# A second gathered column of every eighth slot, fetched row by row from ScalarE's queue

## The chip, the cores and the metric

One core of a Trainium2 chip runs the whole program. The metric is the device time of one execution in microseconds (us), as the median of several runs. Engines are called by the names of the profile: PE is TensorE, PEld its weight loads, DVE is VectorE, ACT is ScalarE, POOL is GpSimd, SP is SyncE.

## The reference

The input is x with 8 images, 64 channels, 256 x 256 pixels, in float32. Two layers follow each other, each added to its input after a group norm:

```python
x = x + spectral(gn(x), weights1, weights2)     # 2-D cosine transform, 32 low modes mixed, back
x = x + attention(gn(x), Wq, bq, Wk, bk, Wv, bv, Wo, bo)

# attention, R = 4 samples for each pixel
Q, K, V = 1x1 convolutions of gn(x)
off = 1x1 convolution of Q                      # 2 numbers for each sample
rx = int(clip(gx + off[:, :, 0], 0, 255)); ry = int(clip(gy + off[:, :, 1], 0, 255))
Kg, Vg = K and V at pixel ry * 256 + rx         # a gather by data
out = sum over r of sigmoid(<Q, Kg[r]> / 8) * Vg[r]
```

Every pixel of every image fetches four rows of K and V, at places that are known only when the offsets are.

## The kernel before

The program is software-pipelined over the 8 images. While image b is in its attention, image b+1 goes through its spectral layer. The attention of an image has 128 slots; a slot (its number is G over all images, 1024 in all) is 512 pixels, laid on 128 partitions with 4 pixels each, so it needs 16 gathered columns: one column is 128 rows of 512 bytes (64 numbers of K and 64 of V of one pixel) from the table `kv_rows` in HBM into the tile `rows`. Eight slots make a turn, and u is the place in the turn; u = 7 is called `LAST`. A quarter of an image's attention is 32 slots, and the spectral work beside it differs by quarter: row transforms (`slot_a`), mode mixing (`slot_b`), back transform (`slot_c`), key/value rows (`slot_d`). The last image has nothing beside it.

Who does what in a slot:

- POOL issues one indirect DMA for each column (line 509), 16 in a slot and 15 in a `LAST` slot. The landing buffers are a ring of four, and a fifth one for `LAST` slots alone.
- DVE works out the positions of slot G+1 (`front`), does the slot's share of spectral work, adds the result of slot G-2 (`finish`), and then attends to slot G-1: a product with q (L909), its sum (L913), after the sigmoid a product with V (L915), and its sum `ysum` (L918).
- ACT copies q of slot G+1 out of PSUM (`qs`), does its share of spectral work (`prepare`), copies q of slot G-1 back into PSUM (`ps_a<-qs`) and takes the sigmoid (L1096). In `slot_d` its share are four copies of key/value rows from PSUM to SBUF (`kvs<-ps_b`) and the DMA that stores them (L1067).
- SP issues loads and stores, and fetches the sixteenth column of each `LAST` slot itself: the 128 positions of this column are worked out a turn ahead (`early_front`), transposed into one partition (`idxt`), and in the slots u = 1 to 7 SP reads 18 or 19 of them into registers with one TENSOR_LOAD (L361) and issues one 512-byte DMA for each (L366). It is `take_rows`, and `HELPED` is the number of columns that POOL keeps.

Each engine runs its own instruction list in the order written; semaphores tie them together. In the list of ACT, what stands between `qs` of slot G+1 and `ps_a<-qs` of slot G-1 delays the attention of slot G-1.

Of the kernel before, what the change touches and what calls it, by code (L numbers as in the profile page):

```python
# [40 lines left out]
P = 128  # L41
# [15 lines left out]
KV = 2 * C  # L57
QO = C + 2 * R
LAST = TURN - 1
HELPED = NG - 1  # L60
EARLY = J - 1
SPREAD = TURN - 1


C_DR = 0
# [83 lines left out]
    return 2 * turns + u // RR + 1 if v < RR - 1 else turns + 1  # L149


def cut(i):

    return P * i // SPREAD


def is_end(s):
# [21 lines left out]
def spectral_conv_and_sampled_attention(nc, x, w1, w2, Wq, bq, Wk, bk, Wv, bv, Wo, bo, consts, out):  # L179
    ctx = ExitStack()  # L180
    with ctx:
# [45 lines left out]
        pose = sb("pose", [P, 2, 1])  # L227
        posei = sb("posei", [P, 2, 1], I32)
        poser = sb("poser", [P, 2, 1])
        abovee = sb("abovee", [P, 2, 1])  # L230
        idxe = sb("idxe", [P, 1])
        idxt = sb("idxt", [1, P], I32)
        prod = sb("prod", [P, NG, C])
        pv = prod
        ysum = sb("ysum", [P, J, C])
# [36 lines left out]
        idx_early = ps_qo[1][0:1, J * QO:J * QO + P]  # L272
# [20 lines left out]
        idxe_ready = sem("idxe_ready")  # L293
        idxt_ready = sem("idxt_ready")
        rows_from_sp = sem("rows_from_sp")
        prod_done = sem("prod_done")
        score_ready = sem("score_ready")
        attn_ready = sem("attn_ready")
# [50 lines left out]
            for k in range(2):  # L349
                eng.wait_ge(kv_stored[k], stored)  # L350

        def take_rows(eng, engine, which, landed, G, u, par):


            if u == 0:
                return
            ready, used = value(eng, (G - u) // TURN + 1), value(eng, G - u)
            lead(eng)
            eng.wait_ge(idxt_ready, ready)
            at_least(eng, pv_done, used)  # L360
            _, picked = nc.values_load_multi_w_load_instructions(  # L361
                idxt[which:which + 1, cut(u - 1):cut(u)], engines=[engine], min_val=0, max_val=H * W - 1,
                skip_runtime_bounds_check_because="the positions are clamped to the image")
            for k, pixel in enumerate(picked):
                p = cut(u - 1) + k
# [378 lines left out]
        def _(dve):  # L744
# [50 lines left out]
            def stage_c(n, s, u):  # L795
                if reached(s, 1):
                    add_planes(n, s - 1, (u - 1) % TURN)

            def statistic(n, phase):

                f = STAT_STEPS * (2 * n + phase)
                dve.wait_ge(bn_done, 2 * SEG * (2 * n + phase + 1))
                v_.tensor_tensor(msq[:, :, :], bnv[:, :, :, 1], bnv[:, :, :, 1], op=ALU.mult).then_inc(stat_step, 1)
                v_.tensor_tensor(st[:, 0:C], bnv[:, :, 0, 1], bnv[:, :, 1, 1], op=ALU.add).then_inc(stat_step, 1)
                v_.tensor_tensor(st[:, C:2 * C], bnv[:, :, 0, 2], bnv[:, :, 1, 2], op=ALU.add).then_inc(stat_step, 1)
                dve.wait_ge(stat_step, f + 3)
# [68 lines left out]
            def early_front(G, s):  # L877


                off = off_early.rearrange("p (r a) -> p r a", a=2)[:, R - 1:R, :]  # L880
# [19 lines left out]
            def attend(G, u):  # L900
# [3 lines left out]
                    dve.wait_ge(gathered[v][k], 16 * columns * buffer_uses(G, u))  # L904
                if u == LAST:
                    dve.wait_ge(rows_from_sp, 16 * P * ((G - LAST) // TURN + 1))
                dve.wait_ge(q_staged, G + 1)
                q_px = q.rearrange("p (j c) -> p j c", j=J).unsqueeze(2).broadcast_to([P, J, R, C])
                v_.tensor_tensor(prod[:, :, :].rearrange("p (j r) c -> p j r c", j=J),  # L909
# [23 lines left out]
            statistic(0, 1)  # L933
            normalisation(0)
            front(0, 0, 0)

            def batch(b, par):
                n = b + 1
# [33 lines left out]
                stage_c(n, SEG, 0)  # L972
                statistic(n, 1)
                normalisation(n)
                slots(dve, lambda s, u: main(3 * SEG + s, u))

            batches(dve, batch)
            finish(B * GROUPS - 2, TURN - 2)
# [5 lines left out]
        def _(act):  # L984
            def copy(o, i):
                return nc.scalar.activation(o, i, ACT.Copy)  # L986

            def keep_rowdct(n, s, u):
                act.wait_ge(rowdct_done, SEG * n + s + 1)
                for i in range(2):  # L990
                    last = copy(T1[:, :, :, bass.ds(2 * s + i, 1)].rearrange("w v k c -> w v (k c)"),
# [18 lines left out]
                copy(V[:, :, :, bass.ds(s, 1)].rearrange("m o h k -> m h (o k)"),  # L1010
                     ps_b[2][0:MODES, 0:P].rearrange("m (h o) -> m h o", h=2)).then_inc(v_written, 1)

            def stage_b(n, s, u):
                if not is_end(s):
                    stage_rows(n, s)
                if reached(s, 2):
                    keep_modes(n, s - 2)
                if reached(s, 1):
                    keep_mixed(n, s - 1)
                if is_end(s):  # L1020
                    keep_modes(n, SEG - 1)
# [22 lines left out]
            def stage_c(n, s, u):  # L1044
                if not is_end(s):
                    stage_channels(n, s, u)
                if reached(s, 2):
                    store_x1(n, s - 2, (u - 2) % TURN)
                if not is_end(s):
# [29 lines left out]
            def front(G, u):  # L1079
# [3 lines left out]
                    act.wait_ge(early_step, 7 * (G // TURN) + 2)  # L1083
                if u == 1:
                    at_least(act, rows_from_sp, 16 * P * ((G - 1) // TURN))
                    copy(idxt[:, :], idx_early).then_inc(idxt_ready, 1)
                at_least(act, q_staged, G - RR + 1)
                copy(qs[:, u % RR, :].rearrange("p (j c) -> p j c", j=J),
                     ps_qo[u % 2][:, 0:QO * J].rearrange("p (j q) -> p j q", j=J)[:, :, 0:C]).then_inc(q_copied, 1)

            def attend(G, u):
                act.wait_ge(q_copied, G + 1)
                at_least(act, pv_done, G)
                copy(q, qs[:, u % RR, :]).then_inc(q_staged, 1)
                act.wait_ge(score_ready, G + 1)
                nc.scalar.activation(attn, score[:, :], ACT.Sigmoid, scale=float(C) ** -0.5)\  # L1096
                    .then_inc(attn_ready, 1)
# [20 lines left out]
            def batch(b, par):  # L1118
# [2 lines left out]
                first = isinstance(b, int) and b == 0  # L1121

                def main(G, u, prepare=None, has_next=True):
                    if has_next:
                        front(G + 1, (u + 1) % TURN)
                    if prepare:
                        prepare()
                    if not isinstance(G, int) or G >= 1:
                        attend(G - 1, (u - 1) % TURN)

                if isinstance(b, int) and b == B - 1:
                    slots(act, lambda s, u: main(G0 + s, u, None, not (isinstance(s, int) and s == GROUPS - 1)),
                          last=True, count=GROUPS)
                    return

                def slot_a(s, u):
                    main(G0 + s, u, lambda: keep_rowdct(n, s, u))

                def slot_b(s, u):
                    main(G0 + SEG + s, u, lambda: stage_b(n, s, u))  # L1140

                def slot_c(s, u):
                    main(G0 + 2 * SEG + s, u, lambda: stage_c(n, s, u))

                def slot_d(s, u):
                    main(G0 + 3 * SEG + s, u, lambda: keep_kv(n, s, u, 1 - par))

                slots(act, slot_a, first=first)
                deviation(n, 0)
# [34 lines left out]
```

## Time and profile before

| what | value |
|---|---|
| time, median of 3 runs | 21104.6 us (21078.45 to 21105.76) |
| time of the profiled execution | 21119.62 us |
| span of its instructions | 21117.7 us |
| busy: POOL / DVE / PE / ACT | 73% / 45% / 41% / 11% |
| granted PE clock, mean | 0.512 |
| POOL's indirect DMAs | 16256 |
| row DMAs issued by SP | 16384 |

The span is the time from the first to the last instruction of the profiled execution. Register, branch and semaphore instructions and the issuing of DMAs don't count as busy; an engine's queue of DMAs has a q behind its name (SPq, ACTq).

### The profile page before, as it was taken

What the parts mean: (1) busy time and instruction counts of PE and PEld (TensorE: products, weight loads), DVE (VectorE), ACT (ScalarE), POOL (GpSimd) and SP (SyncE); (2) the same over time, 40 slices, a digit from 0 to 9 for tenths busy, and PEclk for the clock granted to TensorE, in tenths of its full rate; (3) what the DMA queues carried; (4) which work ended last, traced back from release to release, by engine and by line L of the source; (5) the groups of instructions that cost most, each with busy time, mean ns of one, the idle gap of its engine ahead of it and who ended that gap; (6) DMA issues with size and microseconds to landing.
All of it is one profiled execution on the core that took longest, in us unless ns stands there. A gap on an engine that the chain in (4) does not pass through costs nothing.

```text
span 21117.7 us, 236025 instructions
## 1 busy us (share of the span) xinstructions
PE 8758.8 (41%) x46598; PEld 7972.2 (38%) x46598; DVE 9485.7 (45%) x16627; ACT 2244.6 (11%) x6643; POOL 15380.3 (73%) x16260
## 2 busy tenths in 40 slices
PE   9635353443534434354443534435353453511111
PEld 8634253442534334243343524435243342511111
DVE  2244544445444454445444454444544445444434
ACT  1100010001100011000110001100011000100000
POOL 0477777777777777777777777777777777777777
PEclk9555555555555555555555555555555555555555
DMA  8446353554536545374443744446453564522222
GB/s 163 148 102 120 119 145 110 109 117 125 148 97 113 120 129 142 94 119 117 134 132 97 120 119 137 124 102 117 122 143 111 108 118 120 149 78 66 68 68 64
DMA packets 2162341, 2444.74 MB, mean 116 GB/s; under 512 B 1384976, under 2 KB 1401360, under 8 KB 2161296
## 3 DMA queue, kind: packets, MB, share of 16 engines
q1 hardware_dynamic: 1469072, 965.58, 21.9%
q0 software_dynamic: 520192, 1066.39, 20.0%
q10 hardware_dynamic: 172032, 402.69, 5.2%
q14 instruction: 860, 7.05, 0.1%
q8 instruction: 185, 3.03, 0.1%
HBM read 1896.45 MB, written 536.87 MB: 115 GB/s over the span
## 4 chain that ended last, share of the span: by engine, by line
POOL 72%; issue 23%; PE 3%; POOLq 1%; DMA 0%; ACT 0%; DVE 0%; SPq 0%; ACTq 0%; DVEq 0%
POOL rows L509 72%; PE ps_b L615 1%; PE ps_b L560 1%; PE ps_b L538 1%; POOLq L169 0%; PE ps_b L598 0%; POOLq L176 0%; PE ps_b L547 0%; PE ps_b L588 0%; ACT T1s L986 0%; POOLq L127 0%; PE ps_b L570 0%; DMA x<-x1o 0%; DMA xd<-x 0%; DVE x1o L789 0%
## 5 line engine op out<-in xcount | busy, mean ns | idle before, releaser
L509 POOL DMA_INDIRECT rows<-kv_rows,idx x16256 | 15380.1, 946 | 5724.7 <-issue 4957.8
L664 PE MATMUL ps_y<-cst,ysum 128*64 128x128 f32 x4096 | 1058.1, 414 | 11924.9 <-issue 7096.6
L909 DVE TENSOR_TENSOR prod<-rows,ps_a 128x1024 f32<-128x1024 f32 x1024 | 1250.1, 1221 | 9557.3 <-DMA rows<-kv_rows,idx 6549.4
L664 PEld LDWEIGHTS ps_y<-cst,ysum 128*64 128x64 f32 x4096 | 551.5, 158 | 12180.4 <-issue 12104.9
L643 PE MATMUL ps_qo<-wqo,xg 65*128 65x72 f32 x8192 | 2120.2, 439 | 11.4 <-ACT wqo L986 7.2
L643 PEld LDWEIGHTS ps_qo<-wqo,xg 65*128 65x128 f32 x8192 | 2002.9, 329 | 168.7 <-issue 158.0
L615 PE MATMUL ps_b<-wkv,xd 65*128 65x128 f32 x8192 | 1953.9, 437 | 7.2 <-DMA xd<-x 7.2
L918 DVE TENSOR_REDUCE ysum<-prod 128x256 f32<-128x1024 f32 x1024 | 1930.1, 1885 | 35.0
L615 PEld LDWEIGHTS ps_b<-wkv,xd 65*128 65x128 f32 x8192 | 1934.1, 329 | 18.3 <-issue 9.5
L560 PE MATMUL ps_b<-xds,wm 128*64 128x2 f32 x16384 | 1843.2, 249 | 0.1
L560 PEld LDWEIGHTS ps_b<-xds,wm 128*64 128x64 f32 x16384 | 1822.2, 203 | 49.6 <-issue 49.6
L915 DVE TENSOR_TENSOR prod<-rows,ps_a 128x1024 f32<-128x1024 f32 x1024 | 1251.0, 1222 | 259.4 <-ACT ps_a L1096 258.8
L913 DVE TENSOR_REDUCE score<-prod 128x16 f32<-128x1024 f32 x1024 | 1249.0, 1220 | 35.0
L1096 ACT ACTIVATE ps_a<-score 128x16 f32<-128x16 f32 x1024 | 191.8, 187 | 10068.9 <-DVE score L913 10056.1
L924 DVE TENSOR_TENSOR xg<-ps_y,xg 64x512 f32<-64x512 f32 x1024 | 1087.1, 1062 | 60.9 <-DVE bn L762 50.2
L538 PEld LDWEIGHTS ps_b<-cst,xa 128*128 128x128 f32 x4096 | 901.1, 333 | 29.4 <-issue 17.8
L538 PE MATMUL ps_b<-cst,xa 128*128 128x64 f32 x4096 | 897.6, 415 | 18.9 <-DMA xa<-in_x 18.9
L986 ACT ACTIVATE kvs<-ps_b 128x512 f32<-128x512 f32 (+1 forms) x1280 | 709.7, 554 | 1830.0 <-PE ps_b L615 1447.1
L986 ACT ACTIVATE qs<-ps_qo 128x256 f32<-128x256 f32 x1024 | 390.0, 381 | 3321.8 <-DVE pos L858 2665.5
L789 DVE TENSOR_TENSOR x1o<-ps_b,xa 128x512 f32<-128x512 f32 x512 | 329.5, 685 | 574.1 <-PE ps_b L598 572.5
L598 PE MATMUL ps_b<-kvs,cst 64*128 64x256 f32 x2048 | 543.7, 647 | 6.4 <-DVE x1o L789 5.9
L598 PEld LDWEIGHTS ps_b<-kvs,cst 64*128 64x128 f32 x2048 | 432.1, 323 | 70.8 <-DVE x1o L789 17.1
(89 smaller groups left out, 4884.5 us busy)
## 6 DMA issues: line engine op xcount, KB each, us to landing
xa<-in_x SPq DMA_DIRECT2D x512, 512.0 KB, 4.2
wm<-in_L_conv_weights SPq DMA_DIRECT2D x256, 1024.0 KB
kv_rows<-kvs ACTq DMA_DIRECT2D x256, 1024.0 KB
rows<-kv_rows SPq DMA_DIRECT2D x16384, 0.5 KB
rows<-kv_rows,idx POOLq DMA_INDIRECT x16256
x<-x1o ACTq DMA_DIRECT2D x256, 512.0 KB
xg<-x SPq DMA_DIRECT2D x1024, 128.0 KB, 3.0
xd<-x SPq DMA_DIRECT2D x256, 512.0 KB, 6.4
```

The lines of the kernel that those rows point to most:

```text
L509: nc.gpsimd.indirect_dma_start(out=rows[:, v, k, :], out_offset=None, in_=tab[par], in_offset=bass.IndirectOffsetOnAxis(ap=idx[:, u % RR, ...
L538: last = mm_(T[:, v, i, :], xa[:, u % RP, i, a:a + P], Dr[:, j, :], start=(j == 0), stop=(j == 1))
L560: last = mm_(ps_b[1][0:C, 2 * kw:2 * kw + 2], wm[:, u // 2 % 2, :, MODES * (u % 2) + kw], xds[:, u % 2, kw, :], start=True, stop=True)
L615: last = mm_(ps_b[i % 2][:, KV * j:KV * (j + 1)], px[:, j, :], wkv[:, :], start=True, stop=True)
L643: last = mm_(ps_qo[u % 2][:, QO * j:QO * (j + 1)], px[:, j, :], wqo[:, par, :], start=True, stop=True)
L664: last = nc.tensor.transpose(ps_y[0:C, P * j:P * (j + 1)], ysum[:, j, :], ident)
L909: v_.tensor_tensor(prod[:, :, :].rearrange("p (j r) c -> p j r c", j=J), rows[:, v, :, 0:C].rearrange("p (j r) c -> p j r c", j=J), q_px, ...
L913: v_.tensor_reduce(score[:, :], prod[:, :, :], axis=AX.X, op=ALU.add).then_inc(score_ready, 1)
L915: v_.tensor_tensor(pv[:, :, :], rows[:, v, :, C:KV], attn.unsqueeze(2).broadcast_to([P, NG, C]), op=ALU.mult).then_inc(pv_done, 1)
L918: v_.tensor_reduce(ysum[:, :, :], pv[:, :, :].rearrange("p (j r) c -> p j c r", j=J), axis=AX.X, op=ALU.add)\
L924: v_.tensor_tensor(x1_px, ps_y[0:C, :].rearrange("c (j p) -> c j p", j=J), x1_px, op=ALU.add)\
L986: return nc.scalar.activation(o, i, ACT.Copy)
```

## The change

Two things are changed. POOL keeps 14 columns of a `LAST` slot in place of 15; the freed column is fetched from ACT's queue by `take_rows`, as SP does it for the other, but in four pieces in each of the slots u = 1 to 7: three pieces of 4 or 5 rows before or among the work of `prepare`, and one between the copy of q and the sigmoid. Each piece reads its positions with a TENSOR_LOAD of its own. And the four copies of key/value rows out of PSUM in `slot_d` (and in the same stage before the first attention) go from ACT to DVE, which does them after `front` and before `finish`; ACT keeps the DMA that stores them. The early positions are worked out for two columns at once, and the attention of a `LAST` slot waits for ACT's rows as well.

```diff
-HELPED = NG - 1
+HELPED = NG - 2
+PIECES = 4
-def cut(i):
-    return P * i // SPREAD
+def cut(i, piece=0, pieces=1):
+    a, b = P * i // SPREAD, P * (i + 1) // SPREAD
+    return a + (b - a) * piece // pieces
...
-        idxt = sb("idxt", [1, P], I32)
+        idxt = sb("idxt", [2, P], I32)
...
-        def take_rows(eng, engine, which, landed, G, u, par):
+        def take_rows(eng, engine, which, landed, G, u, par, piece=0, pieces=1):
...
+            if piece == 0:
+                ready, used = value(eng, (G - u) // TURN + 1), value(eng, G - u)
+                lead(eng)
+                eng.wait_ge(idxt_ready, ready)
+                at_least(eng, pv_done, used)
+            a, b = cut(u - 1, piece, pieces), cut(u - 1, piece + 1, pieces)
             _, picked = nc.values_load_multi_w_load_instructions(
-                idxt[which:which + 1, cut(u - 1):cut(u)], engines=[engine], ...
+                idxt[which:which + 1, a:b], engines=[engine], ...
...
# DVE
+            def keep_kv(n, s, u):
+                at_least(dve, kv_stored[u % 2], 16 * (SEG // 2 * n + uses(s, u, 2) - 1))
+                for i in range(4):
+                    dve.wait_ge(kv_ready, GROUPS * n + 4 * s + i + 1)
+                    v_.tensor_copy(kvs[:, u % 2, i, :], ps_b[i % 2][:, :]).then_inc(kv_copied, 1)
...
+                    dve.wait_ge(rows_from_act, 16 * P * ((G - LAST) // TURN + 1))
...
-                slots(dve, lambda s, u: main(3 * SEG + s, u))
+                slots(dve, lambda s, u: main(3 * SEG + s, u, lambda: keep_kv(n, s, u)))
...
# ACT
-            def keep_rowdct(n, s, u):
+            def keep_rowdct(n, s, u, rows_piece=None):
+                if rows_piece:
+                    for i in range(PIECES - 1):
+                        rows_piece(i)
...
-            def stage_b(n, s, u):
+            def stage_b(n, s, u, rows_piece=None):
                 if not is_end(s):
                     stage_rows(n, s)
+                if rows_piece:
+                    rows_piece(0)
                 if reached(s, 2):
                     keep_modes(n, s - 2)
+                if rows_piece:
+                    rows_piece(1)
+                    rows_piece(2)
                 if reached(s, 1):
                     keep_mixed(n, s - 1)
...
             # stage_c likewise: piece 0 after stage_channels, pieces 1 and 2 after store_x1
...
-            def keep_kv(n, s, u, par):
-
-                at_least(act, kv_stored[u % 2], 16 * (SEG // 2 * n + uses(s, u, 2) - 1))
-                for i in range(4):
-                    act.wait_ge(kv_ready, GROUPS * n + 4 * s + i + 1)
-                    copy(kvs[:, u % 2, i, :], ps_b[i % 2][:, :]).then_inc(kv_copied, 1)
+            def keep_kv(n, s, u, par, rows_piece=None):
+                if rows_piece:
+                    for i in range(PIECES - 1):
+                        rows_piece(i)
                 act.wait_ge(kv_copied, GROUPS * n + 4 * s + 4)
...
-            def attend(G, u):
+            def attend(G, u, rows_piece=None):
                 act.wait_ge(q_copied, G + 1)
                 at_least(act, pv_done, G)
                 copy(q, qs[:, u % RR, :]).then_inc(q_staged, 1)
+                if rows_piece:
+                    rows_piece(PIECES - 1)
                 act.wait_ge(score_ready, G + 1)
...
+                    def rows_piece(i):
+                        take_rows(act, mybir.EngineType.Activation, 1, rows_from_act, G, u, par, i, PIECES)
+                table_complete(act, b)
```

## Rows read from the trace of the kernel before

**Rows 1.** The page: busy time by engine, and the chain that ended last.

```profile
PE 8758.8 (41%) x46598; PEld 7972.2 (38%) x46598; DVE 9485.7 (45%) x16627; ACT 2244.6 (11%) x6643; POOL 15380.3 (73%) x16260
...
POOL 72%; issue 23%; PE 3%; POOLq 1%; DMA 0%; ACT 0%; DVE 0%; SPq 0%; ACTq 0%; DVEq 0%
```

**Rows 2.** Waits of POOL, whole span: total us, times, longest us.

```profile
POOL rows L509 <- issue: 4957.8, 16254, 0.3
POOL rows L509 <- DMA kv_rows<-kvs: 766.8, 2, 766.5
```

**Rows 3.** Windows (busy PE, PEld, DVE, ACT, POOL; clock, DMA share, GB/s), two stages.

```profile
1403.00:2039.00 636.00, 361.46 (x2758) 329.69 (x2758) 278.17 (x510) 59.90 (x229) 481.06 (x509) 0.50 0.69 119
...
18573.00:19209.00 636.00, 92.61 (x400) 82.78 (x400) 258.57 (x449) 27.76 (x100) 480.93 (x509) 0.50 0.24 67
```

**Rows 4.** Costliest groups: POOL's gathers (busy us, mean ns, idle before).

```profile
L509 POOL DMA_INDIRECT rows<-kv_rows,idx x16256 | 15380.1, 946 | 5724.7 <-issue 4957.8
```

**Rows 5.** Line L361, four single loads (18, 18, 19, 18 numbers): ns min/median/max.

```profile
L361 SPq TENSOR_LOAD <-idxt x1: 1592/1592/1592, 1889.4 to 1889.4; - x1
...
L361 SPq TENSOR_LOAD <-idxt x1: 4050/4050/4050, 1906.6 to 1906.6; - x1
...
L361 SPq TENSOR_LOAD <-idxt x1: 4253/4253/4253, 1939.4 to 1939.4; - x1
...
L361 SPq TENSOR_LOAD <-idxt x1: 7272/7272/7272, 18264.6 to 18264.6; - x1
```

**Rows 6.** Timeline of SP: one slot's row DMAs (start, duration, count).

```profile
20000.76 7.03 SPq L366 DMA_DIRECT2D rows<-kv_rows  x18
```

**Rows 7.** By line: ACT's store, SP's weight loads, SP's row DMAs, one of them.

```profile
L1067 ACTq DMA_DIRECT2D kv_rows<-kvs x256: 378/382/434, 530.1 to 18542.8; - x128
...
L395 SPq DMA_DIRECT2D wm<-in_L_conv_weights x256: 533/3946/7262, 106.3 to 17226.5; - x128
...
L366 SPq DMA_DIRECT2D rows<-kv_rows x16384: 212/219/4202, 770.7 to 21049.5; - x200
...
L366 SPq DMA_DIRECT2D rows<-kv_rows x1: 930/930/930, 3034.0 to 3034.0; - x1
```

**Rows 8.** Timeline, last image: one attention on DVE and ACT.

```profile
20014.86 1.22 DVE L909 TENSOR_TENSOR prod<-rows,ps_a 128x1024 f32<-128x1024 f32 x1 [11.50 <-DMA rows<-kv_rows,idx]
...
20017.36 0.19 ACT L1096 ACTIVATE ps_a<-score 128x16 f32<-128x16 f32 x1 [15.60 <-DVE score L913]
...
20018.84 1.89 DVE L918 TENSOR_REDUCE ysum<-prod 128x256 f32<-128x1024 f32 x1
...
20020.98 0.38 ACT L986 ACTIVATE qs<-ps_qo 128x256 f32<-128x256 f32 x1 [3.43 <-DVE pos L858]
...
20021.26 0.38 ACT L986 ACTIVATE ps_a<-qs 128x256 f32<-128x256 f32 x1
```

**Rows 9.** Timeline, second, third and fourth quarter: ysum, then the next q copy.

```profile
1569.76 1.89 DVE L918 TENSOR_REDUCE ysum<-prod 128x256 f32<-128x1024 f32 x1
...
1581.07 0.37 ACT L986 ACTIVATE ps_a<-qs 128x256 f32<-128x256 f32 x1
...
2381.94 1.88 DVE L918 TENSOR_REDUCE ysum<-prod 128x256 f32<-128x1024 f32 x1
...
2386.53 0.38 ACT L986 ACTIVATE ps_a<-qs 128x256 f32<-128x256 f32 x1
...
2720.11 1.88 DVE L918 TENSOR_REDUCE ysum<-prod 128x256 f32<-128x1024 f32 x1
...
2731.84 0.39 ACT L986 ACTIVATE ps_a<-qs 128x256 f32<-128x256 f32 x1 [0.64 <-ACT kvs L986]
```

**Rows 10.** Groups by shape: the moved copy, DVE's nearest row, a DVE cast.

```profile
L986 ACT ACTIVATE kvs<-ps_b 128x512 f32<-128x512 f32 x1024 | 611.4, 597 | 1449.6 <-PE ps_b L615 1447.1 <-issue 2.5
...
L789 DVE TENSOR_TENSOR x1o<-ps_b,xa 128x512 f32<-128x512 f32 x512 | 329.5, 685 | 574.1 <-PE ps_b L598 572.5 <-DMA x<-x1o 0.7
...
L864 DVE CAST posi<-pos 128x32 int32<-128x32 f32 x1024 | 207.6, 203 | 35.4
```

More of the change, by code:

```diff
@@ L226, in spectral_conv_and_sampled_attention @@
         xe = sb("xe", [C + 1, GP])
[L227 to L231, printed above, removed]
-        idxt = sb("idxt", [1, P], I32)
+        pose = sb("pose", [P, 2, 2])
+        posei = sb("posei", [P, 2, 2], I32)
+        poser = sb("poser", [P, 2, 2])
+        abovee = sb("abovee", [P, 2, 2])
+        idxe = sb("idxe", [P, 2])
+        idxt = sb("idxt", [2, P], I32)
         prod = sb("prod", [P, NG, C])
@@ L271, in spectral_conv_and_sampled_attention @@
         off_early = ps_qo[0][:, J * QO:J * QO + 2 * R]
-        idx_early = ps_qo[1][0:1, J * QO:J * QO + P]
+        idx_early = ps_qo[1][0:2, J * QO:J * QO + P]
         ps_a = bank("ps_a")
@@ L295, in spectral_conv_and_sampled_attention @@
         rows_from_sp = sem("rows_from_sp")
+        rows_from_act = sem("rows_from_act")
         prod_done = sem("prod_done")
@@ L350, in table_complete @@
                 eng.wait_ge(kv_stored[k], stored)
-        def take_rows(eng, engine, which, landed, G, u, par):
+        def take_rows(eng, engine, which, landed, G, u, par, piece=0, pieces=1):
             if u == 0:
                 return
[L357 to L360, printed above, removed]
+            if piece == 0:
[4 more added lines that the diff above has]
+            a, b = cut(u - 1, piece, pieces), cut(u - 1, piece + 1, pieces)
             _, picked = nc.values_load_multi_w_load_instructions(
-                idxt[which:which + 1, cut(u - 1):cut(u)], engines=[engine], min_val=0, max_val=H * W - 1,
+                idxt[which:which + 1, a:b], engines=[engine], min_val=0, max_val=H * W - 1,
                 skip_runtime_bounds_check_because="the positions are clamped to the image")
             for k, pixel in enumerate(picked):
-                p = cut(u - 1) + k
+                p = a + k
                 eng.dma_start(rows[p:p + 1, RR, HELPED + which, :], tab[par][bass.ds(pixel, 1), :]).then_inc(landed, 16)
@@ L877, in early_front @@
             def early_front(G, s):
-                off = off_early.rearrange("p (r a) -> p r a", a=2)[:, R - 1:R, :]
+                off = off_early.rearrange("p (r a) -> p r a", a=2)[:, R - 2:R, :]
                 done = 7 * (G // TURN)
@@ L935, in _ @@
             front(0, 0, 0)
+            slots(dve, lambda s, u: keep_kv(0, s, u), first=True)
             def batch(b, par):
@@ L1042, in store_x1, with stage_c @@
                     .then_inc(x1_stored[u % 2], 16)
-            def stage_c(n, s, u):
+            def stage_c(n, s, u, rows_piece=None):
                 if not is_end(s):
                     stage_channels(n, s, u)
+                if rows_piece:
+                    rows_piece(0)
                 if reached(s, 2):
                     store_x1(n, s - 2, (u - 2) % TURN)
+                if rows_piece:
+                    rows_piece(1)
+                    rows_piece(2)
                 if not is_end(s):
@@ L1058, in before_c @@
                     at_least(act, kv_stored[k], 16 * (SEG // 2) * n)
-            def keep_kv(n, s, u, par):
-                at_least(act, kv_stored[u % 2], 16 * (SEG // 2 * n + uses(s, u, 2) - 1))
-                for i in range(4):
-                    act.wait_ge(kv_ready, GROUPS * n + 4 * s + i + 1)
-                    copy(kvs[:, u % 2, i, :], ps_b[i % 2][:, :]).then_inc(kv_copied, 1)
+            def keep_kv(n, s, u, par, rows_piece=None):
+                if rows_piece:
+                    for i in range(PIECES - 1):
+                        rows_piece(i)
                 act.wait_ge(kv_copied, GROUPS * n + 4 * s + 4)
@@ L1085, in front @@
                     at_least(act, rows_from_sp, 16 * P * ((G - 1) // TURN))
+                    at_least(act, rows_from_act, 16 * P * ((G - 1) // TURN))
                     copy(idxt[:, :], idx_early).then_inc(idxt_ready, 1)
@@ L1094, in attend @@
                 copy(q, qs[:, u % RR, :]).then_inc(q_staged, 1)
+                if rows_piece:
+                    rows_piece(PIECES - 1)
                 act.wait_ge(score_ready, G + 1)
@@ L1126, in main @@
                     if prepare:
-                        prepare()
+                        prepare(rows_piece)
+                    else:
+                        for i in range(PIECES - 1):
+                            rows_piece(i)
                     if not isinstance(G, int) or G >= 1:
-                        attend(G - 1, (u - 1) % TURN)
+                        attend(G - 1, (u - 1) % TURN, rows_piece)
+                table_complete(act, b)
                 if isinstance(b, int) and b == B - 1:
@@ L1136, in slot_a @@
                 def slot_a(s, u):
-                    main(G0 + s, u, lambda: keep_rowdct(n, s, u))
+                    main(G0 + s, u, lambda rows_piece: keep_rowdct(n, s, u, rows_piece))
                 def slot_b(s, u):
-                    main(G0 + SEG + s, u, lambda: stage_b(n, s, u))
+                    main(G0 + SEG + s, u, lambda rows_piece: stage_b(n, s, u, rows_piece))
                 def slot_c(s, u):
-                    main(G0 + 2 * SEG + s, u, lambda: stage_c(n, s, u))
+                    main(G0 + 2 * SEG + s, u, lambda rows_piece: stage_c(n, s, u, rows_piece))
                 def slot_d(s, u):
-                    main(G0 + 3 * SEG + s, u, lambda: keep_kv(n, s, u, 1 - par))
+                    main(G0 + 3 * SEG + s, u, lambda rows_piece: keep_kv(n, s, u, 1 - par, rows_piece))
                 slots(act, slot_a, first=first)
```

## The prediction

> **What bounds the kernel now.** I read the page first, then POOL's waits, then windows by stage. The chain that ended last is POOL's gathers and the time between them, 72% + 23% of the span, and every other engine is busy for under half of it [rows 1]. The waits say that this chain is never interrupted: one wait of 766.5 us at the start, for the table of the first image, and then 16254 gaps of at most 0.3 us that no engine ended [rows 2]. So a gather costs (15380.1 + 4957.8) / 16256 = 1.251 us from start to start [rows 2, 4]. The windows show the same pace in each stage: 509 gathers in 636 us whether the DMA engines are 69% or 24% busy and whether PE has 361 or 93 us of work [rows 3]. POOL waits neither for positions nor for buffers nor for bandwidth; 767 + 16256 x 1.251 = 21104 us, and some 13 us of last attention behind it, make the span.
>
> **What is removed.** One gather in each of 128 turns: 128 x 1.251 = 160.1 us, all of it on the chain, if nothing else becomes slower than POOL's new pace: a turn of 126 gathers, 157.6 us, or 19.70 us for a mean slot.
>
> **What is added, and where.** The rows go to ACT, which is 11% busy [rows 1]. That share is not the question; the order in ACT's list is. Attention G-1 can't begin before ACT has copied its q, and the next positions, hence the next `qs`, come only after its `ysum`. That is a loop through DVE and ACT, once a slot, in which three pieces now lie, and the fourth lies between the q copy and the sigmoid. I work out the loop for each stage and compare it with 19.70 us.
>
> A piece is a load of 4 or 5 numbers and as many DMAs. SP's 18 rows take 7.03 us, 0.39 us each with the register work between them [rows 6]. A load of 18 numbers took 4.05 us, one of 19 took 4.25 us, so a number costs 0.20 and some 0.40 us are fixed; one load of 18 took only 1.59 us [rows 5]. I take the dearer ones: three pieces (13 or 14 rows) 3 x 0.40 + 13.5 x 0.20 + 13.5 x 0.39 = 9.2 us, the last one (5 rows) 0.40 + 1.0 + 1.95 = 3.4 us.
>
> The last image has nothing else in the loop. Before: `ysum` ends at 20020.73, q is copied at 21.64, 0.9 us later, and the attention itself takes 5.87 us (20014.86 to 20020.73) [rows 8]: with 0.1 us between them a loop of 6.9 us. After: `qs` begins 0.25 us after `ysum`, pieces until 9.45, q copied at 9.8. The sigmoid used to begin 2.50 us after the product, that would be at 12.4; the last piece holds it until 9.45 + 3.4 = 12.85. From sigmoid to the end of `ysum` are 3.37 us: 16.2 us.
>
> The three quarters go the same way [rows 9]:
>
> - Second: before, q is copied 9.8 us after `ysum`, because ACT waits for PE's mixing, a loop of 15.8 us. The pieces fill that wait: 0.25 + 0.6 (its own copies) + 9.2 + about 0.9 = 10.9. With the last piece 10.5 + 3.4 + 3.4 = 17.3 us.
> - Third: 3.1 us before (loop 9.1); 3.1 + 9.2, less 0.7 us of a wait for PE that is now filled, is 11.6; loop 11.2 + 3.4 + 3.4 = 18.0 us.
> - Fourth: 10.2 us before (loop 16.2), set by PE's matmuls of the key/value rows, of which the pieces take the place of ACT's waiting; 10.3 after, loop 9.9 + 3.4 + 3.4 = 16.7 us.
>
> The slot u = 0 has no piece, so a turn is one old loop and seven new ones: 15.0, 17.1, 16.9 and 16.6 us for a mean slot, against 19.70. (The first quarter has one stage copy more than the last image, and lies between.) ACT fits under POOL everywhere; the narrowest margin, 2.6 us in the second quarter, is 2.6 x 8/7 = 3.0 us for a slot with pieces, or 0.16 us for each of its 18.3 rows.
>
> What could a row cost on ACT? No row shows it. Below it is SP's 0.39. Above, ACT's cheapest own DMA takes 0.378 us, though it moves 4 x 128 x 512 numbers [rows 7]; SP's single-row DMA itself takes 0.21 us [rows 7], so 0.18 of its 0.39 lie between, and that makes 0.56, just past break-even. I take 0.39, since it is the same single-row DMA. A load could cost more too: in the fourth quarter one took 7.27 us [rows 5]; 3.2 us more in seven slots of eight give 16.6 + 2.8 = 19.4, still under.
>
> **The copies.** They cost DVE four operations a slot; its nearest row with a 128x512 PSUM operand takes 0.685 us, against ACT's 0.597 [rows 10]. PE hands over a group every 2 us (1024 copies of 0.60 us with 1447 us, 1.4 us each, of waiting for PE), so either engine waits for PE, and DVE waits there for gathers anyway. `finish` now comes some 8 us later, which SP's stores feel and nobody else within a slot. I price them at nothing. The cover is PE's pace; without it they would add 4 x 0.685 = 2.7 us to a loop of 16.7, still under. The wider early positions cost no more instructions: nothing.
>
> One rule speaks against the copies. The trace first: DVE already runs 1024 float32 casts from SBUF to SBUF beside POOL [rows 10], and no gap of POOL is over 0.3 us [rows 2]. The Trainium skill (SBUF — State Buffer, section "SBUF: two separate sides") warns that a float32 `tensor_copy` on DVE can take the port pair that GpSimd needs for writing its descriptors, and so hold up GpSimd's DMAs; it (VectorE: DVE Perf Modes, section "Why PSUM operands drop a tier") also says that an operand in PSUM rules that mode out. By the first rule alone it would be rival three, by the second nothing.
>
> **Sum.** 21117.7 - 160.1 = 20957.6 us of span; the profiled execution's own time is 2 us more than its span, 20959.5. It lies 15 us above the median, so for the median 21104.6 - 160.1 = 20944.5; I say 20945. A difference under 0.2% (42 us) is about what this measurement can't tell from none.
>
> **Rivals.**
>
> 1. *ACT's rows wait behind SP's weight loads* (second quarter). SP and ACT do feel each other: shortly after a store by ACT, a row of SP took 0.93 us in place of 0.21 [rows 7]. SP's weight loads take 3.95 us each, eight a turn [rows 7]. If ACT stood still for all that fall on slots with pieces, 7/8 x 31.6 = 27.6 us, the turn would be 15.8 + 7 x 17.3 + 27.6 = 164.5, 6.9 us over POOL's 157.6; in 28 such turns 194 us are lost, and the time is 21140. With under 20.7 us of it nothing is lost. Against it: SP's loads wait for the mixing (`mixed`), as the q copy does, so they fall behind the first three pieces. The Trainium skill (Perfetto Trace Analysis, section "DMA Instruction — HWDGE (DVE, Sync)") says that the hardware descriptor generator is shared by two sequencers and locked by one DMA until its descriptors are made; that is this rival. Chance 0.09, half of it within 0.2%.
> 2. *ACT becomes the bound* (the other side). From 0.55 us a row the second quarter passes POOL. At 0.79, twice SP's price, each slot with pieces is 7.3 us longer: 21.4 us for a mean slot of the last image, some 23.2 elsewhere; 767 + 896 x 23.2 + 128 x 21.4 + 13 = 24300 us. Just past the point, 1 us over in the quarters beside other work, it is 20945 + 896 = 21840. For it: the row of 0.93 us. Against: it stands in a burst behind a large store. Chance 0.09.
> 3. *Each DVE copy stops POOL.* 896 copies run beside gathers; 896 x 0.685 = 614 us, 21560 us. Chance 0.03.
> 4. *No gain at all*, because DVE at `LAST` waits for ACT's rows and hands back the slack. ACT issues them a slot earlier than they are needed, and POOL has two slots of buffers in hand. Time 21105, chance 0.02.
>
> **How the numbers follow.** The forecast has 0.76, its own range 20905 to 20990 (the runs before lie within 27 us). Rival one adds 0.04 to faster (0.80) and 0.05 to the same, with rival four 0.07; rivals two and three and 0.01 unnamed make slower 0.13. The range goes to 21060 to take in the lighter half of rival one. The rest, 24300 above all, is left out.
>
> **What would show it.** Right: POOL with 16128 gathers, gaps of 0.3 us at most, a mean pace of 1.251 us, and q copies 9 to 12 us behind `ysum`. Rival one: waits of POOL for positions (DVE's `idx`), in the second quarter alone. Rival two: such waits in every quarter, and ACT's DMA issues over 0.3 us. Rival three: POOL's gaps or durations longer in the fourth quarter, where 509 gathers would take more than their 636 us. The prediction fails above all if single-row DMAs cost ACT much more than SP, or if the two engines' issues hold each other up.

## The result and the profile after

The changed kernel takes 20946.5 us (median of 4 runs, 20945.1 to 20946.9) against 21105.2 us of the kernel before on the same chip: a ratio of 0.9926, 95% interval 0.9913 to 0.9938. The gain is 158.7 us; 20945 us and a gain of 160.1 were forecast. The profiled execution has a span of 20944.8 us, 172.9 us less than the one shown before. 160.1 us of that are 128 gathers; the rest is POOL's pace, which was 1250.4 ns from start to start in this execution and 1251.1 in the other, over 16128 gathers 12.5 us. That pace differs from one execution of a kernel to the next: executions of one and the same kernel lie up to some 40 us apart (20919 to 20960 us in experiment 6), so smaller differences are read from the traces and not from the times.

The page of the changed kernel, the lines that answer to [rows 1, 4] (the diff moves the gathers from line 509 to 514):

```profile
PE 8751.8 (42%) x46598; PEld 7966.8 (38%) x46598; DVE 10195.7 (49%) x17651; ACT 1647.7 (8%) x5619; POOL 15247.6 (73%) x16132
...
POOL 72%; issue 23%; PE 3%; POOLq 1%; DVE 0%; DMA 0%; ACTq 0%; ACT 0%; SPq 0%; DVEq 0%
...
L514 POOL DMA_INDIRECT rows<-kv_rows,idx x16128 | 15247.4, 945 | 5684.3 <-issue 4916.6
```

Its waits of POOL, as in [rows 2]:

```profile
POOL rows L514 <- issue: 4916.6, 16122, 0.3
POOL rows L514 <- DMA kv_rows<-kvs: 766.4, 2, 766.1
POOL rows L514 <- DVE idx L883: 1.2, 4, 0.3
```

And the two windows of [rows 3]:

```profile
1403.00:2039.00 636.00, 367.03 (x2779) 333.73 (x2779) 284.36 (x525) 60.79 (x233) 481.03 (x509) 0.50 0.71 119
18573.00:19209.00 636.00, 93.78 (x404) 83.79 (x405) 264.70 (x460) 31.37 (x102) 480.79 (x510) 0.50 0.26 68
```

POOL is as undisturbed as before: 128 gathers fewer, still 509 or 510 in 636 us in both stages, and no gap over 0.3 us behind the start. ACT's busy time has even fallen, from 2244.6 to 1647.7 us: the four copies have left it, and row fetching is not counted as busy, so that number says nothing about its load. The lines of the two functions do (line 371 issues the row DMAs, line 366 loads the positions; ns least/median/most):

```profile
L371 SPq DMA_DIRECT2D rows<-kv_rows x16384: 212/219/4927, 770.3 to 20877.8; - x200
...
L371 ACTq DMA_DIRECT2D rows<-kv_rows x16384: 223/234/1307, 777.2 to 20912.9; - x200
```

```profile
L366 ACTq TENSOR_LOAD <-idxt x3584: 490/1231/4717, 776.5 to 20909.4; - x200
```

A row costs ACT about what it costs SP: 234 ns against 219, and with the register work 0.38 to 0.39 us from one to the next within a piece (median, worked out from the starts). The first row of a piece takes longer: from the end of the load to the end of the last row a piece takes 0.45 us for each of its rows.

### The profile page after: what moved, and what is told of

The parts are those of the page before. It is cut to its first block, busy times and chain, and to the rows that moved or that the text cites. A ratio compares the mean times of both kernels' runs of the same rounds, so it can differ in the third digit from the quotient of the medians.

```text
span 20944.8 us, 290552 instructions
## 1 busy us (share of the span) xinstructions
PE 8751.8 (42%) x46598; PEld 7966.8 (38%) x46598; DVE 10195.7 (49%) x17651; ACT 1647.7 (8%) x5619; POOL 15247.6 (73%) x16132
## 3 DMA queue, kind: packets, MB, share of 16 engines
q1 hardware_dynamic: 1469072, 965.58, 22.3%
q0 software_dynamic: 516096, 1058.00, 20.8%
## 4 chain that ended last, share of the span: by engine, by line
POOL 72%; issue 23%; PE 3%; POOLq 1%; DVE 0%; DMA 0%; ACTq 0%; ACT 0%; SPq 0%; DVEq 0%
POOL rows L514 72%; PE ps_b L620 1%; PE ps_b L565 1%; PE ps_b L543 1%; POOLq L171 0%; PE ps_b L603 0%; POOLq L178 0%; PE ps_b L552 0%; PE ps_b L593 0%; ACTq L371 0%; DMA rows<-kv_rows,idx 0%; ACTq L366 0%; ACT T1s L999 0%; POOLq L128 0%; DMA x<-x1o 0%
## 5 line engine op out<-in xcount | busy, mean ns | idle before, releaser
L808 DVE COPY kvs<-ps_b 128x512 f32<-128x512 f32 x1024 | 707.9, 691 | 1206.5 <-PE ps_b L620 1184.6
L543 PEld LDWEIGHTS ps_b<-cst,xa 128*128 128x128 f32 x4096 | 900.9, 333 | 38.7 <-issue 18.3
L999 ACT ACTIVATE ps_a<-qs 128x256 f32<-128x256 f32 x1024 | 410.4, 401 | 3259.3 <-issue 2546.0
L794 DVE TENSOR_TENSOR x1o<-ps_b,xa 128x512 f32<-128x512 f32 x512 | 329.5, 685 | 580.0 <-PE ps_b L603 578.4
```

The lines of the kernel that those rows point to most:

```text
L543: last = mm_(T[:, v, i, :], xa[:, u % RP, i, a:a + P], Dr[:, j, :], start=(j == 0), stop=(j == 1))
```

## The loops, forecast and measured

The prediction rests on a loop for each stage: from the end of one `ysum` to the end of the next q copy, from the product to the sigmoid, and from the sigmoid to the end of `ysum` (3.36 us everywhere, 0.07 us between). It must stay under POOL's pace of 19.70 us a slot. Worked out from the instruction records of every slot, as a mean in us; the last three columns belong to experiments 6, 8 and 9:

| stage | before | forecast | after | cuts at multiples of 4 | one piece | one piece in front |
|---|---|---|---|---|---|---|
| first quarter | 11.5 | - | 16.7 | 15.6 | 17.9 | 17.9 |
| second | 15.9 | 17.1 | 17.2 | 16.3 | 18.5 | 25.4 |
| third | 9.9 | 16.9 | 18.3 | 16.5 | 18.8 | 19.6 |
| fourth | 16.1 | 16.6 | 19.4 | 16.8 | 18.6 | 18.6 |
| last image | 7.0 | 15.0 | 15.4 | 14.2 | 16.6 | 16.6 |

All five of the changed kernel are under 19.70. A quarter's mean here takes in the slot that runs into the next stage; between the third and the fourth, where DVE works out the group norm, that slot's loop is 27.4 us. So the gain is whole, but in the fourth quarter only 0.3 us are left where 3.1 were forecast. There the last piece, between the q copy and the sigmoid, stands right behind ACT's store of the key/value rows. ACT in one such slot of the changed kernel (timeline: start, duration, in brackets idle time before):

```profile
2724.08 0.42 ACTq L1092 DMA_DIRECT2D kv_rows<-kvs  x1
2724.61 0.39 ACT L999 ACTIVATE ps_a<-qs 128x256 f32<-128x256 f32 x1 [9.35 <-DVE kvs L808]
2728.05 2.20 ACTq L371 DMA_DIRECT2D rows<-kv_rows  x5
2730.30 0.19 ACT L1124 ACTIVATE ps_a<-score 128x16 f32<-128x16 f32 x1 [5.31 <-issue]
```

and the load of five numbers that stands between the q copy and the five rows, by line:

```profile
L366 ACTq TENSOR_LOAD <-idxt x1: 3277/3277/3277, 2724.6 to 2724.6; - x1
```

3.28 us, where the load of this piece takes 1.16 us in the mean in the first quarter: with it the sigmoid begins 5.3 us after the q copy has ended. The mean from product to sigmoid is 4.71 us in this quarter, against 2.5 to 2.6 in the others.

## The experiments

Each ratio is to runs of the kernel before on the same chip, whose median was 21079 us for experiments 1 to 4, 8 and 9 and 21120 for 5 to 7. Diffs are against the changed kernel, in the first against the kernel before.

**1. The copies alone.** POOL keeps 15 columns, ACT fetches nothing, DVE copies the key/value rows.

```diff
+                slots(dve, lambda s, u: main(3 * SEG + s, u, lambda: keep_kv(n, s, u)))   # DVE
-                for i in range(4):                                                        # ACT
-                    act.wait_ge(kv_ready, GROUPS * n + 4 * s + i + 1)
-                    copy(kvs[:, u % 2, i, :], ps_b[i % 2][:, :]).then_inc(kv_copied, 1)
```

> The kernel before with the four key/value copies moved to DVE, and POOL still gathering 15 columns of a LAST slot. Theory (POOL's 16256 gathers at 1.251 us set the time, DVE waits for PE in that place anyway): no change, ratio 1.000 within 0.002, about 21105 us, with no gap of POOL over 0.3 us. Rival (moving the copies off ACT gave part of the gain): 20950 to 21060 us. Rival (a DVE copy stops POOL): 21250 to 21700 us and longer gaps or durations of POOL in the fourth quarter.

Measured: 21077.8 us, ratio 1.000 (0.999 to 1.0009). POOL's waits in it:

```profile
POOL rows L509 <- issue: 4957.3, 16253, 0.3
```

No gap over 0.3 us, with 1024 copies of 0.69 us on DVE, and a gather beside a copy takes 0.946 us like any other. The copies alone cost nothing and gain nothing.

**2. The rows alone.** The changed kernel with the four copies back on ACT, behind the first three pieces.

```diff
                     for i in range(PIECES - 1):
                         rows_piece(i)
+                for i in range(4):
+                    act.wait_ge(kv_ready, GROUPS * n + 4 * s + i + 1)
+                    copy(kvs[:, u % 2, i, :], ps_b[i % 2][:, :]).then_inc(kv_copied, 1)
                 act.wait_ge(kv_copied, GROUPS * n + 4 * s + 4)
```

> The changed kernel with the four copies back on ACT, behind the three pieces of rows. Theory (a loop through ACT and DVE must stay under POOL's 19.70 us a slot): the copies begin only when the pieces end, 9.5 us after ysum, PE stands with both banks full and needs two more groups, so q is copied some 15.5 us after ysum, the loop of the fourth quarter is about 23.5 us in seven slots of eight, 22.6 on the mean, 2.9 us over; 32 slots x 7 images less a lead of some 25 us an image: 460 to 650 us more than the changed kernel, 21400 to 21600 us, with POOL waiting for DVE's idx in the fourth quarter alone. Rival (the copies cost ACT their own 4 x 0.6 us, which fit): 20946 us.

Measured: 22035.9 us, ratio 1.0455 (1.0437 to 1.0472), more than expected. Its waits of POOL, and PE's for the copies:

```profile
POOL rows L514 <- issue: 6031.9, 16117, 27.7
```

```profile
PE ps_b L620 <- ACT kvs L998: 1229.9, 193, 8.9
```

The first three quarters take 629 us each, POOL's pace; the fourth takes 776 to 793 us. ACT reaches the first copy only after three pieces, PE waits for it with its next group, and q comes 16.1 us behind `ysum` instead of 11.2. The mean loop there is 24.5 us; (24.5 - 19.7) x 224 slots are 1075 us, and the time lies 1113 us above what the change gives on this chip (0.9926 x 21079 = 20923).

**3 and 4. A delay of 1 and of 4 us.** One or four idle ACT copies of 1.05 us stand ahead of each q copy; what is computed stays the same.

```diff
                 at_least(act, pv_done, G)
+                for i in range(4):                     # the 1 us kernel: once
+                    at_least(act, spare_done, 4 * G + i)
+                    copy(spare, cst[:, 0:GP].unsqueeze(1).broadcast_to([P, 2, GP])).then_inc(spare_done, 1)
                 copy(q, qs[:, u % RR, :]).then_inc(q_staged, 1)
```

> The changed kernel with one idle ACT copy of 128x1024 (about 1.0 us) ahead of every copy of q. Loops read from the changed kernel's trace (mean slot): 16.7, 17.2, 18.3, 19.4 us in the four quarters and 15.4 in the last image. Theory (only the excess over 19.70 us counts, and POOL is some 25 us ahead): the fourth quarter goes to 20.4, 22 us too long in 32 slots, which the lead takes up: 20946 to 20970 us. Rival (the added time counts wherever a slot has it): 1024 x 1.0, about 22000 us.

> The same with four such copies, about 4.2 us ahead of every copy of q. Theory: loops of 20.9, 21.4, 22.5, 23.6 us, over by 1.2, 1.7, 2.8 and 3.9 us in 32 slots each, 307 us an image, seven images, less one lead: 2100 us more, 22800 to 23200 us; the last image, at 19.6, stays at POOL's pace. Rival (POOL has buffers enough, ACT is off the path): 20946 us. Rival (it counts everywhere): 1024 x 4.2, 25200 us.

Measured: 20962.1 us, ratio 0.9944 (0.9928 to 0.9961), and 22503.1 us, ratio 1.0676 (1.0655 to 1.0697). Waits of POOL, first with 1 us, then with 4:

```profile
POOL rows L516 <- issue: 4943.5, 16113, 6.5
```

```profile
POOL rows L516 <- issue: 6492.5, 16107, 19.4
```

One microsecond lifts the loops to 17.5, 18.0, 19.1, 19.6 and 16.2 us, all under 19.70 in the mean. Even so the median lies about 39 us above 0.9926 x 21079, though the intervals of the two ratios overlap. The trace of this kernel shows 27 us lost, in six gaps of POOL of 4.7 to 7.4 us from one start to the next, at the end of each image from the second to the seventh. There POOL waits for the next image's table (`table_complete`), whose last store ACT issues at the end of the fourth quarter. POOL's waits above count these gaps under `issue`, that is as waits for nothing that the list could name. The list of those who waited for ACT's store of the table has them (total us, times; some 766 us are the start), first in the changed kernel, then here:

```profile
  POOL rows L514: 766.4, 2
```

```profile
  POOL rows L516: 796.2, 7
```

In the changed kernel the last store of the table lands 4.4 to 12.5 us before POOL has issued the last gather of the image, in the kernel before 13.9 to 16.6; with 1 us of delay it lands 2.7 to 5.4 us behind it. So what costs time here is not a mean loop over POOL's pace but a hand-over once an image that the account by loops leaves out: ACT's lag behind POOL at the end of an image.

Four microseconds lift the loops to 20.8, 20.9, 22.3, 21.5 and 19.6: all four quarters pass the pace and take longer than 629 us (the very first, where POOL is still ahead, apart), while the last image, at 19.6, takes 629 us for 32 slots as before. In this kernel the limit of 19.70 is thus met from both sides. The total fell short of the expectation mainly because the fourth quarter pays less: with the delay the last load no longer meets the store, and the sigmoid is back at 2.6 us behind the product, from 4.7.

**5. A DVE copy from SBUF to SBUF.** In every slot of the last image, in which nobody needs `kvs`, DVE copies it within SBUF; the result goes nowhere.

```diff
+                    def spare_copy():
+                        v_.tensor_copy(kvs[:, 1, :, :], kvs[:, 0, :, :])
-                    slots(dve, lambda s, u: main(s, u, None, ...
+                    slots(dve, lambda s, u: main(s, u, spare_copy, ...
```

> The changed kernel with one more DVE tensor_copy, 128x2048 float32 from SBUF to SBUF, in each of the 128 slots of the last image (its values go nowhere). Theory of the rival that was refused (a DVE copy between SBUF tiles keeps POOL from its descriptors): POOL's gap or duration grows by up to the length of the copy, 1 to 2 us, once a slot, 100 to 280 us in the last image. Theory of this study (POOL's gathers are held up by nothing that DVE does): no change against the changed kernel, 509 gathers in 636 us of the last image, no gap over 0.3 us.

Measured: 21045.2 us, ratio 0.9965 (0.995 to 0.998), some 82 us above 0.9926 x 21120 = 20963. The group of the copies, one of them beside a gather, and a window of the last image:

```profile
L970 DVE COPY kvs<-kvs 128x2048 f32<-128x2048 f32 x128 | 159.1, 1243 | 0.0
```

```profile
19004.03 0.94 POOL L514 DMA_INDIRECT rows<-kv_rows,idx  x1 [0.30 <-issue]
19005.26 1.28 DVE L970 COPY kvs<-kvs 128x2048 f32<-128x2048 f32 x1
19005.28 1.38 POOL L514 DMA_INDIRECT rows<-kv_rows,idx  x1 [0.30 <-issue]
```

```profile
19000.00:19636.00 636.00, 89.96 (x388) 80.31 (x389) 291.46 (x473) 30.42 (x99) 485.91 (x492) 0.50 0.25 65
```

The gather that meets the copy takes 1.38 us in place of 0.94. So it is in every slot: 128 gathers are lengthened, by 0.65 us in the mean, 83 us together, and 492 gathers go into 636 us instead of 509. The expectation that nothing on DVE holds POOL up was a miss; what it looked for, gaps, stayed at 0.3 us, and the time went into the gathers themselves. The Trainium skill (SBUF — State Buffer, section "SBUF: two separate sides") warns of this for DVE copies in float32 within SBUF; here the trace agrees, and the 1024 copies out of PSUM of experiment 1 lengthened none. That the source in PSUM is what keeps rival three away is not shown: the copies of the two experiments differ in size too (128x2048 and 128x512), and no run separates the two.

**6. Cuts at multiples of four.** Each piece begins at a multiple of 4 numbers (16 bytes) of `idxt`, and a slot has 16 or 20 rows.

```diff
-    a, b = P * i // SPREAD, P * (i + 1) // SPREAD
-    return a + (b - a) * piece // pieces
+    ends = (0, 20, 36, 56, 72, 92, 108, 128)
+    ...
+    return ends[i] + {20: (0, 4, 12, 16, 20), 16: (0, 4, 8, 12, 16)}[ends[i + 1] - ends[i]][piece]
```

> The changed kernel with the cuts moved to multiples of 4 numbers (20 or 16 rows a slot, pieces of 4 or 8), so that every TENSOR_LOAD begins at a multiple of 16 bytes. Theory (a load that begins there takes about 0.49 us for 4 numbers and 0.75 for 8, another 1.1 to 1.3): ACT's loads fall from 4636 us to about 1900 in all, the mean slot of the fourth quarter from 19.4 to 17 or 18 us, and the time does not move, because POOL is the bound: ratio 0.992. Rival (where a load begins doesn't matter, its slot does): ACT's loads stay near 4600 us.

Measured: ratio 0.9925 (0.9908 to 0.9941), the time of the changed kernel. The loads of this kernel by line:

```profile
L368 ACTq TENSOR_LOAD <-idxt x3584: 479/574/1260, 775.4 to 20880.8; - x200
L368 SPq TENSOR_LOAD <-idxt x896: 1136/1377/4453, 767.4 to 20838.1; - x180
```

ACT's loads take 2128 us together, in place of 4636, and every loop is shorter, the fourth quarter's by 2.6 us. The load behind ACT's store in the fourth quarter, which stands where it stood, takes at most 0.94 us now, so it was dear by its start as well as by its place. No time is gained, because ACT is not what POOL waits for; it is slack, 2.9 us in the narrowest stage.

**7. A third column.** That slack is spent: POOL keeps 13 columns of a `LAST` slot, and the new one goes to SP (80 rows) and ACT (48), with cuts at multiples of four.

```diff
-HELPED = NG - 2
+HELPED = NG - 3
+SP_SHARE = (0, 12, 24, 32, 44, 56, 68, 80)
+ACT_SHARE = (80, 88, 96, 100, 108, 116, 120, 128)
+                parts.append((2, share[u - 1], share[u]))
```

> The aligned kernel with a third column taken from POOL (13 of a LAST slot left): 80 of its rows go to SP, 48 to ACT, in one more load a slot on each. Theory (16000 gathers at 1.2505 us, ACT's and SP's loops still under the new pace of 19.54 us a slot, since ACT saves on its loads what it spends on rows): 767 + 16000 x 1.2505 + 13 = 20788 us where the kernel before takes 21105, ratio 0.985. Rival (ACT's loop passes 19.54 us in the third quarter, or SP is late with its 208 rows in the second): a gain of under 100 us on the changed kernel or a loss, with POOL waiting for idx in that quarter, or DVE for rows in LAST slots.

Measured: 21347.9 us, ratio 1.0109 (1.0092 to 1.0125): a miss, and the side of the rival. Two of PE's waits in it:

```profile
PE ps_b L580 <- DMA wm<-in_L_conv_weights: 554.5, 73, 13.7
PE ps_qo L663 <- DMA xg<-x: 525.1, 126, 6.8
```

Both are new, and both are for loads that SP issues. SP, with 208 rows a turn in place of 128, comes late with the mixing weights; PE's mixing waits for them, the q copy waits for the mixing (22.6 and 19.9 us behind `ysum` in u = 6 and 7), and the second quarter's loop is 21.2 us against a pace of 19.54. The first quarter and the last image, without the mixing weights, do gain: 626 us for 32 slots in place of the changed kernel's 630. The other three take 652, 640 and 662 us in the mean. Of the fourth's excess some 19 us are the wait for the table at the image's end; the rest of what the third and fourth lose was not followed up. I had counted ACT's rows and not what stands behind SP's.

**8 and 9. One piece.** All rows of a slot in one piece with one load, none behind q: in experiment 8 at the place of the first piece (in the second and third quarter behind the staging for PE), in experiment 9 ahead of all stage work.

```diff
-PIECES = 4
+PIECES = 1
...
                 copy(q, qs[:, u % RR, :]).then_inc(q_staged, 1)
-                if rows_piece:
-                    rows_piece(PIECES - 1)
...
                     if has_next:
                         front(G + 1, (u + 1) % TURN)
+                    rows_piece(0)                      # experiment 9; in 8 within prepare, as piece 0
                     if prepare:
```

> The changed kernel with ACT's 18 or 19 rows of a slot in one piece with one load, at the place of the first piece in each stage, and none between the q copy and the sigmoid. Theory (only what lies between qs and the next q copy counts, against POOL's pace of 19.70 us; the cutting itself is worth little): one load of 18 numbers, 0.4 + 18 x 0.20 = 4.0 us, and 18.3 rows x 0.39 = 7.1 us are 11.1 us ahead of the q copy, about 1.7 us more than the three pieces take; the sigmoid falls back to 2.5 us after the product. Mean loops of some 18.2 us in the first quarter, 18.8 in the second, 19.9 in the third, 18.5 in the fourth (its dear last load is gone), 17 in the last image: POOL keeps its pace but perhaps in the third quarter, 224 x 0.2 = 45 us; ratio 0.9925 to 0.9950. Rival (the four pieces are needed for the gain, because one piece stands in the way of the stage work): the loops of the second and third quarter pass 21 us, at least 448 x 1.3 = 580 us, ratio over 1.02.

> The same one piece, but directly behind the front of the next slot, ahead of all the stage work, in the second and third quarter too (in the other stages it stands there already). Theory (the place in ACT's list decides): in the second quarter ACT's staging of T1 starts 11 us later, PE's column transform and mixing behind it too, and the q copy waits for the mixing, about 10 us behind the staging: q 21.5 us after ysum in slots with a piece, a loop of 27 us there and 26 for a mean slot; 224 slots x 6.4 = 1430 us, and up to 200 more in the third quarter. Time 22300 to 22600, ratio 1.06 to 1.07, with POOL's gaps in the second quarter. Rival (ACT has time enough, so the order of the same work doesn't matter): the time of the kernel with the piece behind the staging, ratio 0.9925 to 0.9950.

Measured: 20921.2 us, ratio 0.9925 (0.9908 to 0.9941), and 23070.4 us, ratio 1.0945 (1.0923 to 1.0967). One piece does as well as four, and it takes the dear load out of the fourth quarter. One step earlier in the list, the same piece costs 2149 us. PE's waits for ACT's staging, and DVE's for PE, in experiment 9:

```profile
PE ps_b L593 <- ACT Vs L999: 2248.0, 229, 13.9
PE ps_b L552 <- ACT T1s L999: 2225.5, 255, 13.8
```

```profile
DVE x1o L794 <- PE ps_b L603: 2764.7, 231, 21.7
```

In the changed kernel these waits come to 78.5, 142.4 and 578.4 us. The second quarter came as expected: a loop of 25.4 us, and a mean slot of 25.5. The third was mis-judged: its q copy was early enough (a loop of 19.6), yet a mean slot took 24.1 us. DVE had to wait for PE's planes before it could go on to the attention:

```profile
2567.03 0.52 ACT L999 ACTIVATE Vs<-xd 32x64 f32 x2 [11.83 <-issue]
...
2569.22 0.38 ACT L999 ACTIVATE ps_a<-qs 128x256 f32<-128x256 f32 x1
2570.57 1.29 DVE L794 TENSOR_TENSOR x1o<-ps_b,xa 128x512 f32<-128x512 f32 x2 [14.59 <-PE ps_b L603]
...
2574.29 1.21 DVE L921 TENSOR_TENSOR prod<-rows,ps_a 128x1024 f32<-128x1024 f32 x1
```

The product begins 4.7 us after the q copy has ended, since `x1o` stands ahead of it in DVE's list. The loop through q is not the only one; a second goes from ACT's staging through PE and DVE.

## Why the prediction was right

- **POOL sets the time, and a removed gather is worth 1.251 us.** Right: 158.7 us measured, 160.1 forecast, with POOL's waits unchanged. Experiments 6 and 8 shorten or rearrange ACT's work and leave the time alone, which is the other half of it. The q copies came 9.4 to 12.3 us behind `ysum`, 9 to 12 were forecast.
- **A row costs ACT 0.39 us, as on SP.** Right from row to row: 0.38 to 0.39. The upper bound of 0.56 was far off. The dearer first row of each piece was not counted; even so the three pieces took 9.6 us in the mean, against 9.2, and the last one 3.3 to 3.4 us outside the fourth quarter, against 3.4.
- **A load costs 0.40 us and 0.20 a number.** Right in the sum (4636 us measured, 5.17 a slot with pieces against 5.26), but partly by luck, because two things that were not seen cancel. Where a load begins matters: four numbers take 0.50 us from a multiple of four and 1.10 from elsewhere, five take 0.82 and 1.41 (medians over the whole run). And a load right behind a store of ACT is dearer, which adds some 520 us, worked out against the same pieces in the first two quarters.
- **The loops of the second quarter and the last image**: 17.2 and 15.4 us, 17.1 and 15.0 forecast. **The third**: 18.3 against 16.9. The slot read in [rows 9] was cheaper than the mean of its quarter (9.1 against 9.9 us, most of it the one slot with the group norm), which explains 0.8 of the 1.4. The rest is mainly the load of the second piece, which stands right behind ACT's store of `x1o`: 1.98 us in the mean, against 1.25 in the first two quarters.
- **The fourth quarter's loop: mis-sized**, 19.4 us against 16.6. The term is the last piece: 3.4 us were counted for it and 5.5 measured, which is 1.8 of the 2.8 in the mean slot. Behind ACT's own store its load alone takes 2.9 to 4.7 us from elsewhere and 0.8 to 1.9 from a multiple of four. The other 0.9 is the q copy, 11.2 us behind `ysum` in place of 10.3, and was not followed up. The dear load of [rows 5], 7.27 us in that same quarter, had told of the risk; that the prediction's bad case came out at 19.4 too is coincidence, since it put all of it on the load. That the verdict held rests on 0.3 us. I call the store the cause by its place in time, because the second piece of the third quarter shows the same, and because the dear loads are gone in experiment 4, where a delay lies between the two, and in 8, where no load stands behind the store. In 6 the load still stands there and is cheap, so it takes the store and a start off a multiple of four together.
- **A wait that the prediction left out.** It followed the loop of a slot and not the hand-over of the table once an image. The change moved ACT's last store of the table towards the moment when POOL needs it, from 13.9 us ahead at the least to 4.4. Nothing was lost by it here, which is luck; experiment 3 shows that 1 us more a slot uses it up.
- **The copies cost nothing alone** (experiment 1). But the prediction priced them only as a cost, and they are what makes room for the rows: without them the rows make the kernel 4.55% slower (experiment 2). ACT's own copies stand behind the pieces there, and PE can't go on to its next group until they are done. ACT's copies in another place, ahead of the pieces or between them, were not tried.
- **Rival one, rows behind SP's weight loads**: did not come. Some 780 of ACT's row DMAs were issued while one of SP's weight loads of over 1.5 us was in progress; their median is 224 ns, the longest 662. The lock between two sequencers of which the Trainium skill tells (Perfetto Trace Analysis, section "DMA Instruction — HWDGE (DVE, Sync)") does not show in these rows. It was not isolated by an experiment.
- **Rival two, ACT as the bound**: did not come, but came nearest, in the fourth quarter, by a load and not by a dear row. Experiments 2 and 4 show what it looks like.
- **Rivals three and four**: POOL's durations are unchanged (945 ns), and the gain is whole. Experiment 5 shows that rival three's mechanism is real, for a larger copy within SBUF.

## What to carry to other kernels

An engine that is busy for a tenth of the span can take work off the bounding one, but what counts is where in its list the work stands: write down each loop through that list, also those that go through its other customers, and compare each with the pace of the bound. Moving a wait (here the copies out of PSUM) to an engine that waits anyway can be worth more than the work itself. Look too for the waits that come once an image and not once a slot: they are met by the lag that has built up until then. And read the mean of a stage, not one slot, before trusting a margin of a few microseconds.

## What the runs showed of the hardware

- A load of numbers from SBUF into registers depends on where it begins: on SP the median is 1377 ns with cuts at multiples of four (16 or 20 numbers) and 3932 in the changed kernel (18 or 19 numbers). Right behind a store of ACT, a load of five numbers on ACT from elsewhere than a multiple of four grew to 2.9 to 4.7 us; in experiment 6, in the same place and from a multiple of four, none took over 0.94 us (four numbers).
- A DVE copy of 128x2048 float32 within SBUF (1.24 us) lengthened the indirect DMA that POOL was issuing by 0.65 us in the mean; copies of 128x512 out of PSUM (0.69 us) did not. Whether the size or the source makes the difference is open.
- POOL's gather keeps its 1.25 us whether the DMA engines are 71% or 26% busy, and with ACT's 16384 extra row DMAs beside it.
